# First block: loads, statistics, weight rounding and bias sums in another order

**Profile.** How to read it: one execution, slowest core, us unless ns; L and a number is a source line. 1 busy time by engine, 2 the same in 40 slices (tenths; PEclk the granted TensorE clock), 3 DMA queues, 4 the chain that set the end, 5 groups by cost and what they waited for, 6 DMA issues and landing times. The chain is left out here.

```text
span 2335.1 us, 42500 instructions
## 1 busy us (share of the span) xinstructions
PE 2155.7 (92%) x13914; PEld 1436.5 (62%) x13914; DVE 1798.0 (77%) x4371; ACT 1484.4 (64%) x2611; POOL 1599.4 (68%) x1763
## 2 busy tenths in 40 slices
PE   3999999999999999999999669999999999996994
PEld 2666666666666666666666346666666666664883
DVE  6777777777777777777787558888888898885995
ACT  4545554555455545554555458888888898896883
POOL 5666766676667666766777537887888878883663
PEclk9999999999999999999999869999999999998997
DMA  5000000000000000000000110000000000001554
GB/s 178 28 3 3 4 4 2 2 4 4 2 3 4 4 3 2 4 4 2 3 1 2 28 31 11 16 16 15 16 11 19 16 11 15 7 8 33 161 165 143
DMA packets 59059, 57.50 MB, mean 25 GB/s; under 512 B 9952, under 2 KB 44192, under 8 KB 58720
## 3 DMA queue, kind: packets, MB, share of 16 engines
q1 hardware_dynamic: 52800, 42.54, 6.1%
q0 software_dynamic: 4992, 10.30, 1.3%
q10 hardware_dynamic: 1056, 2.10, 0.3%
HBM read 36.31 MB, written 18.60 MB: 24 GB/s over the span
## 5 line engine op out<-in xcount | busy, mean ns | idle before, releaser
L754 ACT ACTIVATE probT<-score_t 128x512 f32<-128x512 f32 (+3 forms) x768 | 335.0, 488 | 491.2 <-PE score_t L604 486.9
L1022 POOL TENSOR_TENSOR prob_sum<-prob_sum,probT 128x1024 f32<-128x1024 f32 (+3 forms) x256 | 416.3, 1626 | 49.8 <-ACT probT L754 26.8
L850 DVE TENSOR_REDUCE neg_part<-work 128x2 f32<-128x1024 f32 (+3 forms) x256 | 250.2, 1020 | 99.1 <-PE work L584 99.1
L616 PE MATMUL av<-probT,v_sb 128*64 128x512 f32 (+3 forms) x1536 | 286.9, 494 | 0.0
L1631 PE MATMUL l_bank<-l_h,l_w 128*128 128x512 f32 x512 | 230.4, 593 | 1.0 <-ACT l_x L1735 1.0
L1763 DVE TENSOR_SCALAR l_xhat<-l_bank,l_mv,l_rstd 128x128 f32<-128x128 f32 x512 | 173.0, 400 | 48.3 <-POOL l_rstd L1523 42.9
L616 PEld LDWEIGHTS av<-probT,v_sb 128*64 128x64 f32 x1536 | 98.8, 136 | 149.3 <-issue 104.3
L1680 ACT ACTIVATE l_h<-l_bank,l_col 128x512 f32<-128x512 f32 x256 | 175.1, 686 | 22.8 <-PE l_bank L1598 21.5
L1029 POOL TENSOR_TENSOR prob_sum<-probT 128x768 f32<-128x768 f32 x64 | 136.1, 2126 | 54.0 <-ACT probT L754 54.0
L850 DVE TENSOR_REDUCE neg_max<-work 128x2 f32<-128x256 f32 (+3 forms) x128 | 103.2, 825 | 85.0 <-PE work L584 85.0
L1014 POOL TENSOR_SCALAR_AFFINE_SELECT probT<-probT 128x256 f32<-128x256 f32 x256 | 119.5, 467 | 68.6 <-ACT probT L754 68.6
(11 more groups left out here) (301 smaller groups left out, 6103.2 us busy)
## 6 DMA issues: line engine op xcount, KB each, us to landing
e_w_raw<-in_e_w SPq DMA_DIRECT2D x46, 256.0 KB, 2.9
sorted_rows<-sink SPq DMA_DIRECT2D x1, 6072.0 KB, 19.1
e_rows<-sorted_rows SPq DMA_DIRECT2D x23, 264.0 KB, 3.3
l_w<-in_l_w SPq DMA_DIRECT2D x16, 256.0 KB, 2.7
resid<-in_x SPq DMA_DIRECT2D x4, 512.0 KB, 8.1
ffn_x_raw<-in_x SPq DMA_DIRECT2D x32, 64.0 KB, 1.8
out<-resid SPq DMA_DIRECT2D x8, 256.0 KB, 2.3
w_raw<-in_wqkv SPq DMA_DIRECT2D x1, 1536.0 KB, 8.4
```

Of the source, the lines that this page charges most:

```text
L616: ins = pe.matmul(av[half(h), c0:CH], v_sb[:, t // 2 % 2, j, t % 2 * P + h * DH:t % 2 * P + h * DH + DH], probT[:, n % RING, h, c0:CH], st ...
L754: act.activation(probT[:, n % RING, h, c0:CH], st[:, (2 * n + h) % 3, c0:CH], ACT.Exp, scale=SCALE)\
L850: slots.release(dve.tensor_reduce(to.rearrange("p h a -> p (h a)"), work[:, slots.at("rows", n, r), :, 0:width], AX.X, ALU.max, negate=Tru ...
L1022: pool.tensor_tensor(to, to, slot, ALU.add).then_inc(summed.sem, 1)
```

**Old kernel.**

| what | value |
|---|---|
| time, median of 3 executions | 2338.61 us (2337.73 to 2339.71) |
| the profiled execution: time, span | 2336.92 us, 2335.1 us |
| mean granted TensorE clock | 0.977 |
| 0 to 44 us: busy PE, DVE, ACT, POOL | 11.08, 30.43, 21.65, 31.27 us |
| 44 to 82 us: busy PE, DVE, ACT, POOL | 33.26, 26.14, 14.63, 10.27 us |
| 82 to 124 us: busy PE, DVE, ACT, POOL | 41.51, 30.81, 24.03, 31.70 us |

**Reference program.**

```python
xn = _layernorm(x, axis=-1)
x = x + attn(xn, Wqkv_w, Wqkv_b, Wo_w, Wo_b, ghost) + ffn(xn, w_gate, w_up, w_down)

def attn(inputs, ...):
    QKV = inputs @ Wqkv_w.T + Wqkv_b
    ...
    z = jnp.exp(scores - m)
    S = z / (jnp.sum(z, axis=-1, keepdims=True) + ghost.reshape(1, -1, 1, 1))
    A = jnp.einsum('bhqk,bhkd->bhqd', S, V)
    ...
    return A @ Wo_w.T + Wo_b

def ffn(x, w_gate, w_up, w_down):      # fp4_linear rounds x and w to FP4 and multiplies
    h = jax.nn.silu(fp4_linear(x, w_gate)) * fp4_linear(x, w_up)
    return fp4_linear(h, w_down)
```

**Change tried.** The loads of x come ahead of those of `w_down` and the bias, and the qkv weights ahead of these too, each with a semaphore of its own. VectorE measures all four batches first; then it rounds the gate and up weights in two halves and the down weights, with the low halves of two chunks after each. ScalarE makes the high half of the qkv weights after chunk 3, GpSimd the low half. The eight bias sums move to GpSimd in turn -1 of attention, and `ffn_add` waits for them. ScalarE's copy of the attention values goes straight to `av_sb`, where VectorE scales it in place.

```diff
@@ -174,13 +174,12 @@
         w_raw = sbuf(ctx, nc, "w_raw", [P, 3 * HEADS * DH])
         raw.w_rows = w_rows = sbuf(ctx, nc, "w_rows", [P, 6, D])
         raw.wd_rows = wd_rows = sbuf(ctx, nc, "wd_rows", [P, INNER])
-        raw.bias_b = bias_b = sbuf(ctx, nc, "bias_b", [P, D])
         wq_rows = sbuf(ctx, nc, "wq_rows", [P, 6, D])
         wdq_rows = sbuf(ctx, nc, "wdq_rows", [P, INNER])
         stats = sbuf(ctx, nc, "n1_stats", [P, TILES, 6])
         var = sbuf(ctx, nc, "n1_var", [P, TB])
         xn = sbuf(ctx, nc, "n1_x", [P, 4, TC, D])
-        w_t = [sbuf(ctx, nc, f"w_fp4_tmp{i}", [P, 6 * D]) for i in range(2)]
+        w_t = [sbuf(ctx, nc, f"w_fp4_tmp{i}", [P, 3 * D]) for i in range(2)]
         w_max = sbuf(ctx, nc, "w_block_max", [P, 6 * D // QB])
         w_scale = sbuf(ctx, nc, "w_scale", [P, 6 * D // QB])
         w_rinv = sbuf(ctx, nc, "w_scale_inverse", [P, 6 * D // QB])
@@ -194,7 +193,7 @@
             "stat", "aggregated", "shift_links", "shifted"))
         wlinks, wturned, wkept = count("weight_links"), count("weight_turned"), count("weight_kept")
         normed, turned, hi_kept, lo_kept = (count(n) for n in ("x_normed", "x_turned", "x_hi_kept", "x_lo_kept"))
-        biased, w_split, const_made = count("biased"), count("qkv_weights_split"), count("attn_constants_made")
+        w_split, const_made = count("qkv_weights_split"), count("attn_constants_made")
 
         def hold(eng, cnt, n):
 
@@ -231,31 +230,27 @@
             for b in range(1, BATCH):
                 invert_root(b)
             make_sink(pool, k)
-            pool.wait_ge(raw.loaded, 96)
-            for c in range(CHUNKS):
-                pool.wait_ge(normed.sem, c + 1)
-                out = k.resid[:, c * TC:(c + 1) * TC, :]
-                pool.tensor_tensor(out, out, bias_b[:].unsqueeze(1).broadcast_to([P, TC, D]), ALU.add)\
-                    .then_inc(biased.sem, 1)
+            pool.wait_ge(w_split.sem, 1)
+            pool.tensor_tensor(raw.w_lo[:], w_raw[:], raw.w_hi[:].bitcast(F32), ALU.subtract)
 
         @block.tensor
         def _(pe):
-            def turn_weights():
-                pe.wait_ge(wlinks.sem, FP4_LINKS + 2)
-                for j in range(6):
-                    pe.transpose(bank[GATE + j // 3][:, j % 3 * P:(j % 3 + 1) * P], wq_rows[:, j, :], k.ident[:])\
+            def turn_weights(half):
+                pe.wait_ge(wlinks.sem, (half + 1) * FP4_LINKS + 2)
+                for j in range(3):
+                    pe.transpose(bank[GATE + half][:, j * P:(j + 1) * P], wq_rows[:, 3 * half + j, :], k.ident[:])\
                       .then_inc(wturned.sem, 1)
 
             pe.wait_ge(k.made.sem, CONSTANTS)
             for c in range(CHUNKS):
-                if c == 2:
-                    turn_weights()
+                if c in (5, 7):
+                    turn_weights((c - 5) // 2)
                 pe.wait_ge(normed.sem, c + 1)
                 hold(pe, lo_kept, c - 3)
                 for t in range(TC):
                     ins = pe.transpose(bank[c % 4][:, t * P:(t + 1) * P], xn[:, c % 4, t, :], k.ident[:])
                 ins.then_inc(turned.sem, 1)
-            pe.wait_ge(wlinks.sem, 2 * FP4_LINKS + 2)
+            pe.wait_ge(wlinks.sem, 3 * FP4_LINKS + 2)
             for j, (at, w) in enumerate(IC):
                 pe.transpose(bank[DOWN][0:w, j * P:(j + 1) * P], wdq_rows[:, at:at + w], k.ident[:])\
                   .then_inc(wturned.sem, 1)
@@ -280,9 +275,11 @@
                 normalise(c)
                 if c:
                     keep_hi(c - 1)
+                if c == 3:
+                    act.wait_ge(raw.qkv_loaded, 16)
+                    act.activation(raw.w_hi[:], w_raw[:], ACT.Copy).then_inc(w_split.sem, 1)
             keep_hi(CHUNKS - 1)
             act.wait_ge(raw.attn_loaded, ATTN_LOADS)
-            act.activation(raw.w_hi[:], w_raw[:], ACT.Copy).then_inc(w_split.sem, 1)
             for j in range(2):
                 act.wait_ge(wturned.sem, 3 * j + 3)
                 act.activation(raw.wguT[:, j * INNER:(j + 1) * INNER], bank[GATE + j][:, 0:INNER], ACT.Copy)\
@@ -316,19 +313,20 @@
             wchain = Chain(dve, wlinks)
             wchain.link(dve.memset(w_rows[96:P, 2, :], 0.0))
             wchain.link(dve.memset(w_rows[96:P, 5, :], 0.0))
-            statistics(0)
-            dve.wait_ge(raw.loaded, 96)
-            quantize_weights(w_rows[:].rearrange("p t d -> p (t d)"), wq_rows[:].rearrange("p t d -> p (t d)"),
-                             6 * D // QB)
-            for b in range(1, BATCH):
+            for b in range(BATCH):
                 statistics(b)
             low_half(0)
             low_half(1)
+            dve.wait_ge(raw.loaded, 64)
+            for half in range(2):
+                tiles = slice(3 * half, 3 * half + 3)
+                quantize_weights(flat(w_rows[:, tiles, :]), flat(wq_rows[:, tiles, :]), 3 * D // QB)
+                low_half(2 * half + 2)
+                low_half(2 * half + 3)
+            dve.wait_ge(raw.down_loaded, 16)
             quantize_weights(wd_rows[:], wdq_rows[:], INNER // QB)
-            for c in range(2, CHUNKS):
-                low_half(c)
-            dve.wait_ge(w_split.sem, 1)
-            dve.tensor_tensor(raw.w_lo[:], w_raw[:], raw.w_hi[:].bitcast(F32), ALU.subtract)
+            low_half(6)
+            low_half(7)
 
 
 TURNS = BATCH * PAIRS
@@ -452,7 +450,6 @@
         neg_part = sbuf(ctx, nc, "neg_part", [P, 2, 2, TC])
         neg_row = sbuf(ctx, nc, "neg_row", [P, 2, CH], F32R)
         rden = sbuf(ctx, nc, "rden", [P, CH])
-        av_raw = sbuf(ctx, nc, "av_raw", [P, 2, CH])
         av_sb = sbuf(ctx, nc, "av_sb", [P, 2, 2, CH])
         st = psum(ctx, nc, "score_t", [P, 3, CH])
         work = psum(ctx, nc, "work", [P, 2, 2, CH])
@@ -496,7 +493,7 @@
         gated, clamped, sig_made = count("ffn_gate_up_ready", 1), count("ffn_gate_clamped", 1), count("ffn_sigmoid", 3)
         h_made, h_scaled, h_div = count("ffn_h_made", 2), count("ffn_h_scaled", 4), count("ffn_h_divided", 1)
         h_links, hq_done, h_turned = count("ffn_h_links", 4), count("ffn_hq_done", 1), count("ffn_h_turned", 1)
-        downed = count("ffn_down_ready", 1)
+        downed, biased = count("ffn_down_ready", 1), count("bias_added", 0)
 
         def half(h):
             return slice(h * DH, h * DH + DH)
@@ -756,9 +753,8 @@
 
             def copy_av(t, g):
                 act.wait_ge(valued.sem, valued.at(t, TC if g == 0 else UNITS))
-                if t:
-                    act.wait_ge(av_done.sem, av_done.at(t - 1, g + 1))
-                act.activation(av_raw[:, g, :], av[:], ACT.Copy).then_inc(av_out.sem, 1)
+                hold(act, outed, outed.at(t // 2 - 1, g + 1))
+                act.activation(av_sb[:, t % 2, g, :], av[:], ACT.Copy).then_inc(av_out.sem, 1)
 
             def invert(t, g):
                 p = t // 8 * 2 + t % 2
@@ -894,8 +890,8 @@
             def normalised(t, g):
                 dve.wait_ge(inverted.sem, inverted.at(t, g + 1))
                 dve.wait_ge(av_out.sem, av_out.at(t, g + 1))
-                dve.tensor_tensor(av_sb[:, t % 2, g, :], av_raw[:, g, :], rden[:], ALU.mult)\
-                   .then_inc(av_done.sem, 1)
+                own = av_sb[:, t % 2, g, :]
+                dve.tensor_tensor(own, own, rden[:], ALU.mult).then_inc(av_done.sem, 1)
 
             def add_out(t, g):
                 b = t % 8 // 2
@@ -948,6 +944,7 @@
                 dve.tensor_tensor(fh_t[0][:], fh_t[0][:], fh_t[1][:], ALU.subtract).then_inc(h_links.sem, 1)
 
             def ffn_add(m):
+                dve.wait_ge(biased.sem, CHUNKS)
                 dve.wait_ge(downed.sem, m + 1)
                 if second(m - 1):
                     slots.wait_done(dve, "out", m - 1, 1)
@@ -1063,6 +1060,11 @@
                 pool.tensor_tensor(blocks(fh_t[1][:]), blocks(fh_t[0][:]), spread(fh_scale[:]), ALU.mult)\
                     .then_inc(hq_done.sem, 1)
 
+            def add_bias(c):
+                out = k.resid[:, c * TC:(c + 1) * TC, :]
+                pool.tensor_tensor(out, out, raw.bias_b[:].unsqueeze(1).broadcast_to([P, TC, D]), ALU.add)\
+                    .then_inc(biased.sem, 1)
+
             ffn_divide_x(0)
             for t in range(-1, TURNS):
                 for u in range(UNITS):
@@ -1072,6 +1074,8 @@
                         ffn_h(t)
                     if u == 1 and lives(t + 1):
                         ffn_round_x(t + 1)
+                    if t < 0 and 1 <= u <= CHUNKS:
+                        add_bias(u - 1)
                     if u == 4 and lives(t):
                         ffn_divide_h(t)
                     if u == 7 and lives(t):
@@ -2266,6 +2270,9 @@
     raw.neg_cols = sbuf(ctx, nc, "neg_cols", [P, 2, P], F32R)
     raw.loaded = ctx.enter_context(nc.semaphore("ffn_loaded"))
     raw.attn_loaded = ctx.enter_context(nc.semaphore("attn_loaded"))
+    raw.qkv_loaded = ctx.enter_context(nc.semaphore("qkv_weights_loaded"))
```

(10 more changed lines are left out.)

**Predicted.** The change was taken to act only in the first block, 44 of 2335 us, which ends with VectorE's work; its end moves from 43.7 to 43.2 us, so 2338.6 - 0.5 gives about 2338 us, range 2335 to 2341.

**Outcome.** Change in run time: +0.23%.

The kernel with the change takes 2342.81 us, against 2338.61 us before (medians of 20 executions each). The ratio of the two is 1.0023, with a 95% interval of 1.0012 to 1.0033: slower by about a fifth of a per cent. The medians leave 4.2 us to explain. Three of the 40 executions took 4667 us or more; without them the medians are 2342.47 and 2338.60 us. A second set of executions, beside the last experiment, gives 2342.03 against 2337.39 us and the same ratio.

A forecast was written before the change was run, and what follows sets the result against it.

The forecast's parts named there:

- the likeliest case: Whole kernel: 2338.0 us, within 0.2% of before, chance 0.86.
- the step that failed: First block: GpSimd makes the qkv low half beside VectorE, whose end loses that 3.95 us and its 1.96 us wait.
- this idle stretch: First block: VectorE idle from the statistics to chunk 1's low half, about 24.5 us; 17.2 us of work follow.
- ScalarE's second batch: First block: it starts 0.28 us and about 1.5 us more earlier, not 8 us.
- Weights: First block, VectorE: two halves of the gate and up weights at about 4.6 us each, scaled from 352 columns.
- Bias sums: Attention, before the first scores: eight sums, 9.85 us, fit into 13.46 us in which GpSimd idles.
- The way to a slower time: GpSimd's subtraction and bias sums slow VectorE, attention starts 2 to 3 us late: 2341 us; slower had chance 0.06.

The follow-up runs named there:

- the last experiment: The change with VectorE's order altered alone, the first half of the gate and up weights rounded straight behind the statistics: 2339.03 us, ratio 1.0007.

**Why the prediction was wrong.**

The prediction was 2338.0 us, with 2335 to 2341 us as its range and no measurable difference as the likeliest case. Measured were 2342.81 against 2338.61 us, slower by 0.23%.

**The main cause, and the step that failed.** The prediction let GpSimd make the low half of the qkv weights "beside" VectorE, at no cost to it, and took VectorE's own 3.95 us off the end. Beside that 6.69 us subtraction a VectorE operation on 24 columns took 4.00 us instead of 0.18, until GpSimd was done, and attention started at 46.29 us instead of 44.00. With the subtraction left out it took 0.18 us again, attention started at 42.42 us instead of 46.29 us, and the time was 2336.13 us, where the kernel before took 2336.82 on the same chip. With the low half put back on VectorE attention started at 45.42 us and the time was 2338.92 us. So the moved work saved 3.35 us and cost 3.82. Cutting GpSimd's subtraction into six pieces gave 3.48 us of lost time and 2341.71 us.

This is close to a rule that the Trainium skill states, in SBUF — State Buffer, Who interferes with whom: VectorE and GpSimd share a pair of SBUF ports, which the one that starts first keeps "for the whole instruction", and VectorE wants it for copies, casts and tensor-scalars in their two-port modes and for a tensor-tensor with two SBUF inputs beside a GpSimd operation that reads SBUF. Beside GpSimd's subtractions and bias sums the runs agree: tensor-scalar, cast and the two-input tensor-tensor waited (4.00, 0.69, 1.20 us); the reduction at 0.54 us, the reciprocal at 0.30 us and the low halves with one input in PSUM at 0.69 us did not. One GpSimd operation does not fit. Its power of 128x8, a tensor-tensor that reads two SBUF tiles, ran from 24.20 to 25.87 us by the profile, and beside it VectorE's two tensor-scalars on 24 columns took 0.18 us each and its two-input tensor-tensor 0.56 us, the same as with GpSimd idle. By the page they should have waited; the measurement decides, and no run shows why they did not.

**Its place in the order.** The stall reaches the end because VectorE has rounding to do just then, and it has that because it was idle for 6.79 us before, waiting for ScalarE's high half of chunk 1. With the first half of the rounding put into that stretch, and low halves read from PSUM beside GpSimd's unchanged work, attention started at 41.98 us and the time fell from 2342.03 to 2339.03 us on the same chip. Against the 42.42 us with the subtraction left out, the filled idle stretch itself is worth 0.4 us; the rest is the stall avoided. The prediction saw this idle stretch and priced what lies behind it well: it had the end of VectorE's rounding and low halves at 42 us, 43.2 us with a wait for ScalarE; without the subtraction it was 41.84 us.

**ScalarE's second batch.** Predicted 0.28 us and about 1.5 us more; measured 2.37 us (23.51 to 21.14). Right in kind, and mis-sized by 0.6 us in the change's favour. The constants run faster where VectorE measures instead of rounding.

**Weights.** The halves were to take 4.6 us each; the first took 4.5 us (23.91 to 28.38 us). Right.

**Bias sums.** That they fit into GpSimd's idle time was right, 9.89 us with 4.58 us to spare. That they cost nothing there was not: two VectorE operations took 0.69 and 1.20 us instead of 0.17 each, 1.55 us together. In the first block the last of the same sums had stretched VectorE's low half of the weights to 3.95 us, against 3.36 us without them. With the attention parts of the change alone the kernel took 2333.99 us where before took 2336.82: moving the sums and scaling the copied values in place lost nothing.

**The way to a slower time.** The prediction named it, GpSimd's long subtraction and the bias sums slowing VectorE beside them and attention starting 2 to 3 us late, at 2341 us, and gave slower a chance of 0.06. That is what happened (2.3 us late), and the row for it was there: a GpSimd select had taken 0.82 us beside VectorE's rounding and 0.29 us beside its statistics. It was used for GpSimd's gain and not turned round for VectorE's loss. The range ended where this case began.

**The sum in the trace.** Attention starts 2.3 us later. TensorE gives 0.8 us back: before, the matmuls of 512 columns in the first projection took 0.63 us up to the twelfth and last, after the change they did so up to the eighth, and the last three took 0.39 us. The two small operations on 8 columns cost 0.7 us, and a lower granted clock hits the value projection 0.2 us harder. The first scores come 2.5 us late, at 70.99 us. The other profile of the same changed kernel had no lower clock in this stretch (1.00 from 60 to 64 us against 0.57) and was 1.6 us late at the corresponding matmuls. So 1.6 to 2.5 us of the 4.2 are shown. The profile of before had such a stretch as well, which blurs the comparison. All eight profiles, with the lowest granted clock of any 4 us slice between 48 and 72 us and the median time against that of before measured beside it:

| kernel | attention starts | first scores | between | lowest clock | time against before |
|---|---|---|---|---|---|
| before | 44.00 us | 68.50 us | 24.5 us | 0.62 | |
| the change | 46.29 us | 70.99 us | 24.7 us | 0.57 | +4.2 us |
| the change, second profile | 46.26 us | 70.13 us | 23.9 us | 1.00 | +4.6 us |
| subtraction in six pieces | 45.89 us | 70.62 us | 24.7 us | 0.60 | +4.9 us |
| subtraction left out | 42.42 us | 66.33 us | 23.9 us | 1.00 | -0.7 us |
| low half on VectorE | 45.42 us | 69.27 us | 23.9 us | 1.00 | +2.1 us |
| rounding in the idle stretch | 41.98 us | 68.28 us | 26.3 us | 0.50 | +1.6 us |
| attention parts alone | 43.61 us | 67.11 us | 23.5 us | 1.00 | -2.8 us |

Between profiles whose clock stayed at 1.00, the change's first scores come 3.0 us behind those of the kernel that has its attention parts and the first block of before (70.13 and 67.11 us).

**What stays open.** The rest lies later. In this pair of profiles attention adds 0.8 us over its turns, but in the second profile of the change it adds nothing. Another 1.8 us appear between the end of attention (1306.8 us before) and 1388 us in both profiles of the change, and 1.6 us of it are still there at 1402 us, in code that it does not touch, where the granted clock moves between its two levels in other places each time. With the low half on VectorE or left out 1.4 and 1.5 us come there, but only 0.1 and 0.2 us are left at 1402 us; with the subtraction in pieces it is 1.8 and then 0.5 us, with the rounding in the idle stretch 1.1 us at both, with the attention parts alone 0.7 us and then 0.6 us less than before. (These times are those of VectorE's tensor operations, of which all kernels have the same ones in this code.) Nor does the start of attention alone order the times in the table: the earliest start, 41.98 us, goes with 1.6 us above before, and 43.61 us with 2.8 us below. No run isolates this part, and no cause is claimed.

**What to carry to other kernels.**

Before moving SBUF work from VectorE to GpSimd, list what VectorE does in that very stretch: here a 6.69 us move took 3.82 us from it, and nothing where VectorE had only PSUM reads and a reduction. Cutting the work into six pieces won back only 0.34 us of the 3.82, since four VectorE operations each met a piece of their own. When statistics or loads are moved ahead, ask what the engine then waits for, and fill that stretch with the work that does not depend on it, the more so where that work would otherwise meet GpSimd's.

**What the runs showed of the hardware that was not expected.**

The profile books the time for which VectorE waits for GpSimd as busy time of the waiting operation: 24 columns, 4.00 us. A mean over a line hides it, and only the timeline shows it.

Six subtractions of GpSimd in a row did not shut VectorE out until the last: behind each of the last four, one waiting operation of VectorE got in (1.04, 0.85, 1.57 and 1.30 us). And GpSimd's power of 128x8, 1.67 us long, shut out none.

The clock can take back an earlier start. With attention starting at 41.98 us the granted clock was 0.86 from 52 to 56 us, in which TensorE was busy for 1.67 us, and 0.50 from 56 to 60 us, the lower of its two levels (1.2 of 2.4 GHz). With GpSimd's subtraction left out, start 42.42 us, TensorE was busy for 1.87 us from 52 to 56 us and the clock stayed at 1.00 throughout; with the attention parts alone, start 43.61 us, it stayed at 1.00 from 56 to 64 us too, and the two profiles of the change differ in the same way. That moves about as much time as the change does in this stretch, and neither the start of attention nor these busy times tell which profile it hits.
